# A deformable 3x3 convolution on one core: VectorE's small clear behind every second tile instead of behind each

## The chip, the cores and the metric

The kernel runs on one core of one Trainium2 chip. The metric is the device time of one execution in microseconds (us).

## The reference

The input is `x`, four images of 256 channels by 96 x 96 pixels in float32. A 3x3 convolution (27 output channels) gives, for each pixel and each of nine taps, an x offset, a y offset and a mask value. Each tap is sampled bilinearly at its shifted place, multiplied by its mask, and the nine samples are reduced by a second weight; batch norm and ReLU follow.

```python
om = _conv3x3(x, w_off) + b_off[None, :, None, None]
off_x = om[:, 0:K]
off_y = om[:, K:2 * K]
mask = jax.nn.sigmoid(om[:, 2 * K:3 * K])
...
sy = off_y + ky[None, :, None, None] + gy[None]
sx = off_x + kx[None, :, None, None] + gx[None]
val = jax.vmap(_bilinear_sample)(x, sy, sx)
val = val * mask[:, None]
out = jnp.einsum('nckhw,ock->nohw', val, w.reshape(COUT, CIN, K))
inv = gamma * jax.lax.rsqrt(var + EPS)
out = out * inv[None, :, None, None] + (beta - mean * inv)[None, :, None, None]
return jax.nn.relu(out)
```

## The kernel before, in words

**Tiles.** The pixels are cut into 48 blocks of 8 image rows (12 per image). A block has 768 pixels, which are 6 tiles of 128 pixels, in two groups of three. A block is worked off in 18 steps `s` (two groups times nine taps), each of three tiles `j`: 54 tiles a block, 2592 in all. One tile is one tap of 128 pixels.

**Corner table.** For each image a table in HBM holds, for each padded pixel, its 256 channels and the difference to the row below. PE turns the rows of `x` (L716), ACT copies them to `trow` (L420), DVE takes the row differences (L547, `difference`, four times a block, behind steps 6, 8, 9 and 10), and SP writes the table (L290). This is done 12 blocks ahead, so for the first 36 of the 48 blocks; I call these the turning blocks. The offsets' convolution (L708) runs five blocks ahead, and DVE turns its result into indices and weights by ten small operations (`coordinate`, L561 to L582), one a tile, from step 5 to the first tile of step 8, in 44 of the 48 blocks.

**The tile's path.** POOL issues one indirect DMA a tile (L405): 128 rows of 4 KB from the table into one of 18 slots of `corners` (a ring of six steps of three tiles). It waits only for the semaphore `mixed` of the tile that used the slot 18 tiles ago. When the rows have landed, DVE adds the row differences (`lerp`, L599, 128x512), ACT scales the left half (L444), DVE adds the right half (`mix`, L608, 128x256), PE transposes the result (L742), ACT copies it out (L451), and PE multiplies it by the weights (L755). ACT's L456 and L459 finish a group, and SP stores it (L305).

**DVE's order.** In its loop (L620 to L640) DVE takes for each tile the lerp of the tile three further on, then a `coordinate` operation where there is one, then the mix. `give_way` (L614) writes zeros to a piece of 128x16 of the tile `breath`, which nothing reads; it stands behind the mix wherever no `coordinate` operation stood ahead of it, and not in the last five steps of the last block. `take_block` (L587, L588) stands behind step 3 and `take_offsets` (L537) behind steps 4 and 17.

The order on each engine is written out by hand. The lines that matter:

```python
mix(b, par, s, j)
if not spaced and not (last and s > TRIPLES - RING):
    give_way((TRI * s + j) % 9)
...
pool.wait_ge(mixed, b * (TRIPLES * TRI) + (TRI * s + j + 1))
```

Of the kernel before, what the change touches and what calls it, by code (L numbers as in the profile page):

```python
# [15 lines left out]
TRI = 3  # L16
# [5 lines left out]
TRIPLES = GROUPS * TAPS  # L22
# [3 lines left out]
RING = 6  # L26
# [45 lines left out]
def build(nc, x, w_off, b_off, w, gamma, beta, mean, var, ident_in, sel_in, grid_in, top_in, out):  # L72
# [8 lines left out]
    with ctx:  # L81
# [452 lines left out]
        def _(dve):  # L534
            def take_offsets(a, part, bank):
                dve.wait_ge(om_ready, a * 2 + (part + 1))
                op = nc.vector.tensor_tensor(  # L537
                    om[:, TRI * part:TRI * (part + 1), :],
                    bank[:, GPIX:GPIX + TRI * NOFF].rearrange("p (t n) -> p t n", n=NOFF),
                    grid[:, TRI * part:TRI * (part + 1), :], ALU.add)  # L540
                op.then_inc(z_free, 1)

            def difference(a, par, u):

                dve.wait_ge(xt_free, a * VISITS + (u + 4))
                rows = rows_of(a)
                nc.vector.tensor_tensor(rows[:, 2 * u:2 * u + 2, 1, :], rows[:, 2 * u + 1:2 * u + 3, 0, :],  # L547
                                        rows[:, 2 * u:2 * u + 2, 0, :], ALU.subtract).then_inc(differed, 1)
# [36 lines left out]
            def take_block(b, par):  # L585

                nc.vector.tensor_copy(idx_cur[par][:, :], idx_all[:, ds((b % KEPT) * IDX, IDX)])  # L587
                nc.vector.tensor_copy(wts_cur[par][:, :], wts_all[:, ds((b % KEPT) * WTS, WTS)]).then_inc(cur_ready, 1)  # L588

            def lerp(b, par, s, j):  # L590

                slot, tap, h = (TRIPLES * par + s) % RING, s % TAPS, s // TAPS
                use = (TRIPLES * par + s) // RING + 1
                if s == 0 and j == 0:
                    dve.wait_ge(cur_ready, b + 1)
                dve.wait_ge(gathered[slot][j], (b - par) * (16 * TRIPLES // RING) + 16 * use)
                col = ((TRI * h + j) * FACTORS + WY) * TAPS + tap
                rows = corners[:, slot, j, :].rearrange("p (x d c) -> p x d c", x=2, d=2)
                nc.vector.scalar_tensor_tensor(  # L599
                    rows[:, :, 0, :], rows[:, :, 1, :], wts_cur[par][:, col:col + 1],  # L600
                    rows[:, :, 0, :], ALU.mult, ALU.add).then_inc(lerped, 1)

            def mix(b, par, s, j):

                slot, tap, h = (TRIPLES * par + s) % RING, s % TAPS, s // TAPS
                dve.wait_ge(product, b * (TRIPLES * TRI) + (TRI * s + j + 1))
                col = ((TRI * h + j) * FACTORS + WX1) * TAPS + tap
                nc.vector.scalar_tensor_tensor(  # L608
                    val[s % 2][:, j, :], corners[:, slot, j, 2 * C:3 * C], wts_cur[par][:, col:col + 1],
                    val[s % 2][:, j, :], ALU.mult, ALU.add).then_inc(mixed, 1)  # L610

            def give_way(k):

                nc.vector.memset(breath[:, k, :], 0.0)  # L614

            def stage_b(b):

                par, last = b % 2, b == BLOCKS - 1
                turning, convolving, left = b + BPI < BLOCKS, b + LEAD < BLOCKS, b + LEAD - 1 < BLOCKS
                for s in range(TRIPLES):  # L620
                    for j in range(TRI):
                        if s + 1 < TRIPLES:
                            lerp(b, par, s + 1, j)
                        elif not last:
                            lerp(b + 1, 1 - par, 0, j)
                        step = TRI * (s - COORDS_AT) + j
                        spaced = left and 0 <= step < MATH
                        if spaced:
                            coordinate(b + (LEAD - 1), step)
                        mix(b, par, s, j)  # L630
                        if not spaced and not (last and s > TRIPLES - RING):
                            give_way((TRI * s + j) % 9)
                    if turning and s in DIFF_AT:
                        difference(b + BPI, par, DIFF_AT.index(s))
                    if convolving and s == TAKE_AT:
                        take_offsets(b + LEAD, 0, z_bank[0])
                    if left and s == LATE_TAKE_AT:
                        take_offsets(b + (LEAD - 1), 1, z_bank[1])
                    if s == NEXT_AT and not last:
                        take_block(b + 1, 1 - par)  # L640
# [53 lines left out]
            for b in range(BLOCKS):  # L694
                stage_b(b)
# [188 lines left out]
```

## Time and profile before

| | before |
|---|---|
| median of 3 runs | 3779.83 us (3779.25 to 3782.24) |
| the profiled execution's own time | 3777.97 us |
| its span | 3776.2 us |
| PE, ACT busy | 3469.0 us (92%), 2267.1 us (60%) |
| DVE, POOL busy | 3188.0 us (84%), 2797.3 us (74%) |
| DMA | 1518.59 MB, 402 GB/s over the span |
| granted TensorE clock, mean | 0.993 |

The span is the time from the first to the last recorded instruction; what lies around it is 1.8 us. "Busy" of an engine is the time in which it has an instruction under way. The share of the 16 DMA engines is the time that their packets took, and it can read a little over 1. A step's work on DVE, ACT and PE can stand at another place than the gather that feeds it, since POOL runs ahead.

### The profile page before, as it was taken

What the parts mean: (1) busy time and instruction counts of PE and PEld (TensorE: products, weight loads), DVE (VectorE), ACT (ScalarE), POOL (GpSimd) and SP (SyncE); (2) the same over time, 40 slices, a digit from 0 to 9 for tenths busy, and PEclk for the clock granted to TensorE, in tenths of its full rate; (3) what the DMA queues carried; (4) which work ended last, traced back from release to release, by engine and by line L of the source; (5) the groups of instructions that cost most, each with busy time, mean ns of one, the idle gap of its engine ahead of it and who ended that gap; (6) DMA issues with size and microseconds to landing.
All of it is one profiled execution on the core that took longest, in us unless ns stands there. A gap on an engine that the chain in (4) does not pass through costs nothing.

```text
span 3776.2 us, 50932 instructions
## 1 busy us (share of the span) xinstructions
PE 3469.0 (92%) x14806; PEld 2200.6 (58%) x14806; DVE 3188.0 (84%) x8196; ACT 2267.1 (60%) x4237; POOL 2797.3 (74%) x2600
## 2 busy tenths in 40 slices
PE   8799999999999999999899999999999999999888
PEld 6565555555555555555556655555556566555555
DVE  4788888888888888888888888888888988988887
ACT  4566655665566656666556655656566666666555
POOL 0777777777777777777777777777777777777775
PEclk9899999999999999999999999999999999999999
DMA  9999999999999999999999999999999999999997
GB/s 316 407 411 411 411 411 408 410 410 399 409 399 410 409 406 411 400 404 403 409 410 394 410 411 410 411 392 410 411 408 406 410 410 410 405 409 409 400 404 305
DMA packets 455931, 1518.59 MB, mean 402 GB/s; under 512 B 48073, under 2 KB 73673, under 8 KB 455369
## 3 DMA queue, kind: packets, MB, share of 16 engines
q0 software_dynamic: 373248, 1359.12, 90.1%
q1 hardware_dynamic: 82404, 156.20, 11.4%
q8 instruction: 120, 1.97, 0.2%
q14 instruction: 159, 1.30, 0.1%
HBM read 1399.51 MB, written 115.62 MB: 401 GB/s over the span
## 4 chain that ended last, share of the span: by engine, by line
DMA 44%; issue 24%; DVE 15%; POOL 13%; PE 3%; SPq 1%; ACT 0%; POOLq 0%; ACTq 0%; DVEq 0%
DMA corners<-corner_table,idx_cur 44%; POOL corners L405 13%; DVE corners L599 7%; DVE val L608 6%; PE acc L755 2%; DVE trow L547 1%; SPq L266 1%; DVE corners L547 0%; PE vt L742 0%; DMA corner_table<-trow 0%; DMA corner_table<-corners 0%; PE zo L708 0%; DMA corners<-in_x 0%; ACT corners L505 0%; SPq L290 0%
## 5 line engine op out<-in xcount | busy, mean ns | idle before, releaser
L405 POOL DMA_INDIRECT corners<-corner_table,idx_cur x2592 | 2795.3, 1078 | 947.1 <-issue 813.7
L599 DVE SCALAR_TENSOR_TENSOR corners<-corners,wts_cur 128x512 f32<-128x512 f32 x2592 | 1940.6, 749 | 524.0 <-DMA corners<-corner_table,idx_cur 427.4
L755 PE MATMUL acc<-val_c,w_cko 128*128 128x384 f32 x6912 | 2376.6, 488 | 0.9 <-ACT val_c L451 0.9
L444 ACT ACTIVATE val<-corners,wts_cur 128x256 f32<-128x256 f32 x2592 | 1274.5, 507 | 988.6 <-DVE corners L599 982.3
L755 PEld LDWEIGHTS acc<-val_c,w_cko 128*128 128x128 f32 x6912 | 1259.5, 191 | 720.8 <-issue 18.5
L608 DVE SCALAR_TENSOR_TENSOR val<-corners,wts_cur,val 128x256 f32<-128x256 f32 x2592 | 1237.8, 478 | 4.0 <-ACT val L444 3.7
L742 PE MATMUL vt<-ident,val 128*128 128x128 f32 x5184 | 827.4, 280 | 276.4 <-DVE val L608 273.7
L742 PEld LDWEIGHTS vt<-ident,val 128*128 128x128 f32 x5184 | 604.1, 142 | 593.2 <-DVE val L608 397.7
L451 ACT COPY val_c<-vt 128x768 f32<-128x768 f32 x864 | 690.7, 799 | 325.2 <-PE vt L742 324.5
L708 PE MATMUL xt<-xs,woff_c 128*96 128x384 f32 x528 | 204.5, 484 | 0.0
L708 PE MATMUL zo<-xs,woff_c 128*96 128x384 f32 (+3 forms) x560 | 204.5, 464 | 0.0
L614 DVE MEMSET breath<- 128x16 f32 x2137 | 153.9, 72 | 0.0
L708 PEld LDWEIGHTS zo<-xs,woff_c 128*96 128x96 f32 x560 | 87.5, 163 | 64.1 <-issue 41.1
L708 PEld LDWEIGHTS xt<-xs,woff_c 128*96 128x96 f32 x528 | 83.7, 163 | 65.4 <-issue 42.6
L547 DVE TENSOR_TENSOR trow<-trow 96x512 f32<-96x512 f32 x160 | 106.5, 671 | 17.0 <-ACT trow L505 17.0
L456 ACT ACTIVATE out_sb<-acc,bn_bias,bn_scale 128x384 f32<-128x384 f32 x96 | 64.2, 669 | 72.4 <-PE acc L755 71.9
L459 ACT ACTIVATE out_sb<-acc,bn_bias,bn_scale 128x384 f32<-128x384 f32 x96 | 64.5, 672 | 56.7 <-PE acc L755 56.7
L716 PEld LDWEIGHTS zo<-ident,xs 128*96 128x96 f32 x498 | 59.4, 127 | 46.2 <-issue 27.5
L716 PE MATMUL zo<-ident,xs 128*96 128x128 f32 x498 | 77.4, 273 | 0.0
L420 ACT COPY trow<-zo 96x512 f32<-96x512 f32 (+1 forms) x144 | 76.4, 531 | 0.0
L732 PEld LDWEIGHTS zo<-sel,zc 96*128 96x128 f32 x288 | 39.8, 192 | 14.0 <-issue 7.7
L732 PEld LDWEIGHTS xt<-sel,zc 96*128 96x128 f32 x264 | 36.5, 192 | 11.7
(84 smaller groups left out, 640.1 us busy)
## 6 DMA issues: line engine op xcount, KB each, us to landing
corner_table<-trow SPq DMA_DIRECT2D x40, 1536.0 KB, 14.8
corners<-corner_table,idx_cur POOLq DMA_INDIRECT x2592, 16.4
out<-out_sb SPq DMA_DIRECT2D x96, 384.0 KB, 8.9
xs<-in_x SPq DMA_DIRECT2D x80, 384.0 KB, 8.3
corner_table<-corners SPq DMA_DIRECT2D x8, 1536.0 KB, 9.6
xs<-in_x SPq DMA_DIRECT2D x4, 672.0 KB, 8.8
corners<-in_x SPq DMA_DIRECT2D x3, 768.0 KB, 6.4
trow<-in_L_conv_w SPq DMA_DIRECT2D x2, 1152.0 KB, 13.1
```

The lines of the kernel that those rows point to most:

```text
L405: nc.gpsimd.indirect_dma_start(out=corners[:, slot, j, :], out_offset=None, in_=tables[m], in_offset=bass.IndirectOffsetOnAxis(ap=idx_cur[ ...
L420: nc.scalar.copy(rows_of(a)[:, 2 * v:2 * v + rows, 0, :], bank[0:W, 0:rows, :]).then_inc(xt_free, 1)
L444: nc.scalar.activation(val[s % 2][:, j, :], corners[:, slot, j, 0:C], ACT.Copy, scale=wts_cur[par][:, col:col + 1]).then_inc(product, 1)
L451: nc.scalar.copy(val_c[s % 2][:, :, :], vt[s % 2][:, :, 0:GPIX]).then_inc(evicted, 1)
L547: nc.vector.tensor_tensor(rows[:, 2 * u:2 * u + 2, 1, :], rows[:, 2 * u + 1:2 * u + 3, 0, :], rows[:, 2 * u:2 * u + 2, 0, :], ALU.subtract ...
L599: nc.vector.scalar_tensor_tensor(rows[:, :, 0, :], rows[:, :, 1, :], wts_cur[par][:, col:col + 1], rows[:, :, 0, :], ALU.mult, ALU.add).th ...
L608: nc.vector.scalar_tensor_tensor(val[s % 2][:, j, :], corners[:, slot, j, 2 * C:3 * C], wts_cur[par][:, col:col + 1], val[s % 2][:, j, :], ...
L614: nc.vector.memset(breath[:, k, :], 0.0)
L708: mm = nc.tensor.matmul(bank[0:3 * DXP, at:at + count], woff_c[:, half * 3 + ky, :], rows, start=(k == 0), stop=(k == HALVES * 3 - 1 and n ...
L716: return nc.tensor.transpose(out, row, ident[:, :])
L742: mm = nc.tensor.transpose(vt[s % 2][:, half, j * P:(j + 1) * P], val[s % 2][:, j, half * P:(half + 1) * P], ident[:, :])
L755: mm = nc.tensor.matmul(acc[oh][:, 0:GPIX], w_cko[:, half * TAPS + tap, oh * P:(oh + 1) * P], val_c[s % 2][:, half, :], start=(tap == 0 an ...
```

## The change

The clear of `breath` is left out behind every tile whose number in its block, 3 s + j, is even. Nothing else is touched. On DVE 2137 of these instructions become 1068; the rows of PE, ACT, POOL and SP stay the same, one by one.

```diff
                         mix(b, par, s, j)
-                        if not spaced and not (last and s > TRIPLES - RING):
+                        if not spaced and (TRI * s + j) % 2 and not (last and s > TRIPLES - RING):
                             give_way((TRI * s + j) % 9)
```

The first place is DVE in a turning block, from the last `coordinate` operation (L582, first tile of step 8) to the second tile of step 9. L599 is the lerp, L608 the mix, L547 the row difference. Before:

```order
L599 SCALAR_TENSOR_TENSOR corners<-corners,wts_cur 128x2x256
L582 TENSOR_TENSOR wts_all<-mask,wts_all 128x6x9
L608 SCALAR_TENSOR_TENSOR val<-corners,wts_cur,val 128x256
L599 SCALAR_TENSOR_TENSOR corners<-corners,wts_cur 128x2x256
L608 SCALAR_TENSOR_TENSOR val<-corners,wts_cur,val 128x256
L614 MEMSET breath 128x16
L599 SCALAR_TENSOR_TENSOR corners<-corners,wts_cur 128x2x256
L608 SCALAR_TENSOR_TENSOR val<-corners,wts_cur,val 128x256
L614 MEMSET breath 128x16
L547 TENSOR_TENSOR trow<-trow 96x2x256
L599 SCALAR_TENSOR_TENSOR corners<-corners,wts_cur 128x2x256
L608 SCALAR_TENSOR_TENSOR val<-corners,wts_cur,val 128x256
```

The same piece after the change:

```order
L599 SCALAR_TENSOR_TENSOR corners<-corners,wts_cur 128x2x256
L582 TENSOR_TENSOR wts_all<-mask,wts_all 128x6x9
L608 SCALAR_TENSOR_TENSOR val<-corners,wts_cur,val 128x256
L599 SCALAR_TENSOR_TENSOR corners<-corners,wts_cur 128x2x256
L608 SCALAR_TENSOR_TENSOR val<-corners,wts_cur,val 128x256
L614 MEMSET breath 128x16
L599 SCALAR_TENSOR_TENSOR corners<-corners,wts_cur 128x2x256
L608 SCALAR_TENSOR_TENSOR val<-corners,wts_cur,val 128x256
L547 TENSOR_TENSOR trow<-trow 96x2x256
L599 SCALAR_TENSOR_TENSOR corners<-corners,wts_cur 128x2x256
L608 SCALAR_TENSOR_TENSOR val<-corners,wts_cur,val 128x256
L614 MEMSET breath 128x16
```

The clear between the mix of tile 26 and the row difference is gone. From tile 25 to tile 35 (the end of step 11) there were eleven clears, and now there are six.

The second place is DVE at step 4, up to `take_offsets` (L537), as a piece of the difference:

```order
-L614 MEMSET breath 128x16
-L599 SCALAR_TENSOR_TENSOR corners<-corners,wts_cur 128x2x256
-L608 SCALAR_TENSOR_TENSOR val<-corners,wts_cur,val 128x256
-L614 MEMSET breath 128x16
-L599 SCALAR_TENSOR_TENSOR corners<-corners,wts_cur 128x2x256
-L608 SCALAR_TENSOR_TENSOR val<-corners,wts_cur,val 128x256
-L614 MEMSET breath 128x16
+L599 SCALAR_TENSOR_TENSOR corners<-corners,wts_cur 128x2x256
+L608 SCALAR_TENSOR_TENSOR val<-corners,wts_cur,val 128x256
+L614 MEMSET breath 128x16
+L599 SCALAR_TENSOR_TENSOR corners<-corners,wts_cur 128x2x256
+L608 SCALAR_TENSOR_TENSOR val<-corners,wts_cur,val 128x256
 L537 TENSOR_TENSOR om<-zo,grid 128x81
```

Of step 4's three clears one, that of tile 13, is left.

## Rows read from the trace of the kernel before

**Rows 1.** The page: GB/s in 40 slices; the gathers' queue (packets, MB, share)
```profile
GB/s 316 407 411 411 411 411 408 410 410 399 409 399 410 409 406 411 400 404 403 409 410 394 410 411 410 411 392 410 411 408 406 410 410 410 405 409 409 400 404 305
q0 software_dynamic: 373248, 1359.12, 90.1%
```
**Rows 2.** Groups of instructions: busy, mean ns of one, idle before, releaser
```profile
L405 POOL DMA_INDIRECT corners<-corner_table,idx_cur x2592 | 2795.3, 1078 | 947.1 <-issue 813.7
L599 DVE SCALAR_TENSOR_TENSOR corners<-corners,wts_cur 128x512 f32<-128x512 f32 x2592 | 1940.6, 749 | 524.0 <-DMA corners<-corner_table,idx_cur 427.4
L608 DVE SCALAR_TENSOR_TENSOR val<-corners,wts_cur,val 128x256 f32<-128x256 f32 x2592 | 1237.8, 478 | 4.0 <-ACT val L444 3.7
L614 DVE MEMSET breath<- 128x16 f32 x2137 | 153.9, 72 | 0.0
```
**Rows 3.** Waits of the whole span: us in total, times, longest us
```profile
POOL corners L405 <- DVE val L608: 133.4, 316, 6.7
```
**Rows 4.** POOL's line 405: duration min/median/max ns; landing times
```profile
L405 POOL DMA_INDIRECT corners<-corner_table,idx_cur x2592: 932/972/3456, 96.3 to 3743.7; - x200
DMA to landing us min/median/max: 8.7/16.4/20.8
```
**Rows 5.** Timeline of DVE, block 20, steps 8 and 9: start, us, instruction
```profile
1696.41 0.47 DVE L608 SCALAR_TENSOR_TENSOR val<-corners,wts_cur,val 128x256 f32<-128x256 f32 x1
1696.80 0.74 DVE L599 SCALAR_TENSOR_TENSOR corners<-corners,wts_cur 128x512 f32<-128x512 f32 x1
1697.47 0.47 DVE L608 SCALAR_TENSOR_TENSOR val<-corners,wts_cur,val 128x256 f32<-128x256 f32 x1
1697.89 0.07 DVE L614 MEMSET breath<- 128x16 f32 x1
...
1702.43 0.07 DVE L614 MEMSET breath<- 128x16 f32 x1
```
**Rows 6.** Timeline of POOL beside it
```profile
1696.48 2.27 POOL L405 DMA_INDIRECT corners<-corner_table,idx_cur  x1 [0.30 <-issue]
...
1701.97 0.93 POOL L405 DMA_INDIRECT corners<-corner_table,idx_cur  x1 [0.30 <-issue]
```
**Rows 7.** Windows of block 20 (steps 5-7, 8-11, 12-16): us, busy, clock, DMA share, GB/s
```profile
1683.80:1695.62 11.82, 11.13 (x50) 7.10 (x50) 11.79 (x29) 7.66 (x16) 9.08 (x10) 1.00 1.03 409
1695.62:1711.57 15.95, 15.36 (x64) 9.74 (x65) 15.21 (x40) 10.91 (x21) 12.90 (x11) 1.00 1.03 409
1711.57:1737.22 25.65, 21.25 (x89) 12.94 (x88) 17.56 (x46) 12.68 (x24) 20.10 (x19) 1.00 1.03 412
```
**Rows 8.** Line 405 in steps 8-11 of block 24, then in steps 12-16
```profile
L405 POOL DMA_INDIRECT corners<-corner_table,idx_cur x8: 937/2044/2269, 2006.7 to 2020.5; - x8
DMA to landing us min/median/max: 10.4/11.5/12.7
L405 POOL DMA_INDIRECT corners<-corner_table,idx_cur x21: 933/937/2228, 2020.5 to 2047.1; - x21
```
**Rows 9.** Windows, line 599 alone: all of blocks 20, 24 and 38
```profile
1663.68:1740.98 77.30, 40.36 (x54) 1.00 1.03 411
1974.26:2051.93 77.67, 40.32 (x54) 0.98 1.01 391
3046.89:3118.62 71.73, 40.56 (x54) 1.00 1.03 410
```
**Rows 10.** Windows: part of block 24's steps 8-11, and the kernel's end
```profile
2015.00:2019.00 4.00, 4.00 (x22) 2.69 (x21) 4.00 (x11) 3.33 (x7) 3.39 (x3) 1.00 0.81 266
3750.00:3754.00 4.00, 3.63 (x16) 2.13 (x15) 3.71 (x7) 2.23 (x4) 0.00 (x0) 1.00 0.18 72
3754.00:3758.00 4.00, 3.73 (x18) 2.36 (x17) 3.69 (x7) 2.23 (x4) 0.00 (x0) 1.00 0.06 26
```
**Rows 11.** Timeline of DVE at the kernel's end
```profile
3754.93 0.75 DVE L599 SCALAR_TENSOR_TENSOR corners<-corners,wts_cur 128x512 f32<-128x512 f32 x1
3756.19 0.75 DVE L599 SCALAR_TENSOR_TENSOR corners<-corners,wts_cur 128x512 f32<-128x512 f32 x1
```

## The prediction

> **What bounds the kernel now.** I read the page's slices first. DMA moves 399 to 411 GB/s in nearly every slice between the first and the last, with no quieter stretch that lasts [rows 1]. POOL's gathers carry 1359.12 MB in 2592 pieces, 0.524 MB each, which is 1.28 us at 410 GB/s. So a block of 54 gathers can't take less than 69 us. A turning block takes 77.30 us and block 38, which writes no table, 71.73 us [rows 9]; the rest is table, input and output. Then the groups: DVE has 524.0 us of idle time ahead of its lerps, 427.4 of it for gathers to land [rows 2]. DVE waits for DMA; DMA does not wait for DVE. The bound is DMA.
>
> The third view is how far POOL is ahead. A gather lands 16.4 us after its issue in the median [rows 4]; at 1.28 us each that is some 12 to 13 gathers under way. POOL itself is far less idle than its 74% tells. A gather takes it 1078 ns in the mean and the gap behind it 0.30 us [rows 2, 6], so 2592 x 1.38, some 3580 us, of its 3647 us from first to last issue [rows 4], and 133.4 us are waits for a free slot [rows 3]. Its shortest gather takes 932 ns; the 146 ns between that and the mean, 378 us in all, are what the clear is about.
>
> The fourth view is DVE's and POOL's timeline side by side. At 1696.48 POOL starts a gather while DVE has just begun a mix (1696.41). DVE goes mix, lerp, mix with no clear between, and the gather ends at 1698.75, after 2.27 us, 0.86 us behind the clear that starts at 1697.89 [rows 5, 6]. The gather at 1701.97 finds a clear at 1702.43 and ends after 0.93 us. So POOL is held while DVE's two-input operations follow each other closely, and a clear or a pause of DVE lets it in.
>
> **The change, part by part.** It removes 1069 clears on DVE. At 72 ns each [rows 2] that is 77 us of DVE time. Nothing of it reaches the end: where DVE waits for a landing, it waits that much longer (the cover is the 427.4 us). If DVE were the bound, the 77 us would come off in full. No transfer, no wait and no other engine's instruction changes.
>
> What it costs lies with POOL. Two kinds of stretch must be kept apart.
>
> Where DVE waits for landings, each tile has a pause ahead of its lerp. A tile takes DVE 0.749 + 0.478 us, less the 0.17 us by which the instructions overlap (two mixes without a clear between start 1.06 us apart [rows 5]), against 1.28 us for its data. Without the clear the pause is longer, so POOL is let in once a tile as before. I take zero. In block 20's steps 12 to 16, DVE is busy 17.56 of 25.65 us and POOL issues 19 [rows 7].
>
> Where DVE has extra work it runs without pauses: step 4, and from step 5 to step 11 of a turning block. DVE is busy 11.79 of 11.82 us in steps 5 to 7 and 15.21 of 15.95 us in steps 8 to 11 [rows 7]. In steps 5 to 7 no clear stands before or after the change, and POOL issues 10 in 11.82 us there: the small coordinate operations let it in. The change bites in tiles 25 to 35, where eleven clears become six. Now POOL issues 11 gathers there in block 20 and 8 in block 24 [rows 7, 8]. If each pause-free pair of tiles lets in one gather, six to seven remain: up to four lost in a block like 20, one or two in a block like 24. Each lost gather is 1.28 us off the lead. Step 4 may cost half a gather more.
>
> What a thinner lead costs can be read from block 24, which had by chance what the change will bring to all. POOL's gathers there took 2044 ns in the median, eight in steps 8 to 11, and they landed after 10.4 to 12.7 us, where the median of all is 16.4 [rows 4, 8]. The sixteen DMA engines were busy only 0.81 at 2015 to 2019 [rows 10] and the block moved 391 GB/s, not 411. Yet it took 77.67 us, against 77.30 for block 20 [rows 9]: 5% less bandwidth, 0.5% more time. The reason stands at the end of the kernel. The last gather is issued at 3743.7 [rows 4]; from 3754 to 3758 the DMA share is 0.06, one sixteenth, so one engine works alone, while DVE's lerps still start 1.26 us apart, as landings come [rows 10, 11]. One engine is behind the others by several gathers and sets the pace; the others can run dry without cost as long as that one has a backlog. In block 24 its gathers still took at least 10.4 us. The least that a gather took at all is 8.7 us [rows 4].
>
> And the lead comes back. In steps 12 to 16 POOL of block 24 issued 21 gathers in 26.26 us, block 20's 19 in 25.65 [rows 7, 8], and these steps are 15 tiles: other transfers take 8 us a block (77.3 less 69) in which POOL can gain 8 / 1.24 = 6 gathers, 1.24 us being its shortest cycle (932 ns and the gap).
>
> **The sum.** Per turning block I take between 0 and 0.37 us (block 24 less block 20). Times 36 blocks that is 0 to 13 us. I take 5, nearer to the lower end, since part of block 24's 0.37 is in its neighbours' scatter too, and since only some blocks would come to be as thin. The blocks after 36 cost nothing: they have no row differences, so their pauses stay. 3777.97 + 5 = 3783 against the profiled execution; the median of the runs is 1.9 us above that execution, so 3784 to 3785. I forecast 3784 us, no change that can be measured: about 0.2% (7.6 us) is what a measurement of this kernel can tell.
>
> **A rule against the trace.** The 2.27 us row says that a two-input operation in SBUF holds up POOL's issue, and that a boundary between two of them need not let it in. The Trainium skill ("SBUF — State Buffer", "Who interferes with whom") says such an operation contends only with a GpSimd instruction that reads SBUF, and infers that descriptor generation needs the write side, so that it is free. By that rule the clears do nothing and leaving them out costs exactly 0; the trace disagrees for this instruction, by 2.27 us against 0.93, and my sum doesn't use it.
>
> **The rivals.**
>
> *POOL becomes the bound (slower).* Place: tiles 25 to 35 of each turning block. If POOL loses more there than it can win back in the rest of the block, the lead shrinks from block to block until it is gone, and then every gather that is lost costs its 1.28 us. The room is what decides: 133.4 us of slot waits over 48 blocks are 2.8 us a block, two gathers, plus what POOL's other waits give back. With four lost, two a block remain uncovered in blocks like 20, and none to speak of in blocks like 24; one uncovered gather a block is 36 x 1.28 = 46 us, less the first 8 or so that the lead of 12 pays (10 us): 3784 + 36 = 3820 us. Two would be 3865. For it: POOL is the second busiest resource, and 0.30 + 0.932 us is only 4% under the 1.28 us of the data. Also, if clears matter in paused stretches too, it comes sooner. Against it: block 24's lead recovered from its thinnest place by itself, since 21 gathers went out in the next 26 us. A milder form, in which each turning block costs 0.37 to 1 us, gives 3793 to 3816.
>
> *DVE's time comes back (faster).* Where DVE runs without a pause, each clear taken out lets it free slots sooner. In steps 8 to 11 of 36 blocks that is 5 x 72 ns x 36 = 13 us at most: 3767 us. Against it: POOL waits for a slot only 133.4 us in all, and hardly there, and each landing of the ring is paced by DMA. With 77 us of DVE on the path it would be 3703, which the 427.4 us of waits exclude.
>
> *The clears do nothing.* If a pause or any boundary lets POOL in as a rule and the row of 2.27 us is an exception, the time is 3780 us. That is within the forecast's case. That the change doesn't do what it says can be left out: the order of DVE's instructions shows 1068 clears.
>
> **How the numbers follow.** No change, by a lead that gets thinner or by clears that do nothing: 0.52. Slower: 0.41, most of it between 3790 and 3825. Faster: 0.07. The range is 3774 to 3822: below it lie the faster case's far half, above it the slower case with more than one uncovered gather a block, together about 0.2. The likeliest case's own range is 3774 to 3787.
>
> **What would show it.** Right: clears x1068; L405's mean up from 1078 to some 1130 to 1200 ns, with more gathers of 2 us and over in steps 8 to 11; median landing down from 16.4 to 13 to 15 us; GB/s dips to 390 and below in more blocks, while a turning block still takes 77.3 to 77.8 us; slot waits of 133.4 us nearly gone; DVE's wait for landings up by about the 77 us. Wrong: POOL's slot waits at zero with landings at 9 us or less for whole blocks, and turning blocks of 78.5 us or more, would be the slower rival; a time under 3772 would mean that DVE's clears were on the path, or that the shortest way of POOL got shorter without them.

## The result, and the profile after

| | before | after |
|---|---|---|
| median (20 runs each) | 3780.41 us | 3773.25 us |
| lowest to highest | 3774.69 to 3785.29 | 3766.87 to 3778.49 |
| ratio, 95% interval | | 0.9982 (0.9976 to 0.9989) |
| the profiled execution's span | 3776.2 us | 3773.2 us |

The change makes the kernel 7.2 us faster, 0.18%. Its interval doesn't reach 1, so there is a change, though its size is just inside the 0.2% that I had called no change. The forecast was 3784 us and its range began at 3774, so it missed by size and by sign. A second set of runs gave 0.9981 (0.9972 to 0.9990).

The first view is the page of the changed kernel: span, the engines' busy time (us, share, instructions), GB/s in 40 slices, and the queue q14, which carries pieces of the engines' programs (count of pieces, MB, share).

```profile
span 3773.2 us, 49863 instructions
PE 3462.5 (92%) x14806; PEld 2199.9 (58%) x14806; DVE 3167.0 (84%) x7127; ACT 2264.5 (60%) x4237; POOL 2792.9 (74%) x2600
...
GB/s 316 381 411 411 410 412 411 410 409 407 408 394 411 410 410 411 406 409 403 406 410 394 411 411 411 410 407 409 408 409 403 410 410 410 407 410 410 400 405 309
...
q14 instruction: 150, 1.23, 0.1%
```

The groups of instructions answer to [rows 2], the waits to [rows 3], and the landing times to [rows 4].

```profile
L405 POOL DMA_INDIRECT corners<-corner_table,idx_cur x2592 | 2791.0, 1077 | 948.2 <-issue 819.2
L599 DVE SCALAR_TENSOR_TENSOR corners<-corners,wts_cur 128x512 f32<-128x512 f32 x2592 | 1943.0, 750 | 539.3 <-DMA corners<-corner_table,idx_cur 433.3
L608 DVE SCALAR_TENSOR_TENSOR val<-corners,wts_cur,val 128x256 f32<-128x256 f32 x2592 | 1238.4, 478 | 7.6 <-ACT val L444 7.1
L614 DVE MEMSET breath<- 128x16 f32 x1068 | 76.9, 72 | 0.0
```

```profile
POOL corners L405 <- DVE val L608: 129.0, 293, 6.6
...
L405 POOL DMA_INDIRECT corners<-corner_table,idx_cur x2592: 932/972/3501, 99.9 to 3740.7; - x200
...
DMA to landing us min/median/max: 6.3/16.4/20.7
```

The reader is to see that POOL does not notice the change. Its gather takes 1077 ns in the mean, where [rows 2] have 1078; it waits 129.0 us for slots, where [rows 3] have 133.4; the median landing is 16.4 us in both. Gathers of 2 us and over number 128, where the kernel before had 127. The gathering itself is shorter: 3740.7 less 99.9 is 3640.8 us, against 3647.4 in [rows 4]. And one small row moved with the clears: q14 has 150 pieces, where the page of before has this:

```profile
q14 instruction: 159, 1.30, 0.1%
```

1069 instructions fewer, nine pieces fewer. 1.30 MB in 159 pieces is 8 KB a piece.

### The profile page after: what moved, and what is told of

It is laid out like the page before. It is cut to its first block, busy times and chain, and to the rows that moved or that the text cites. A ratio compares the mean times of both kernels' runs of the same rounds, so it can differ in the third digit from the quotient of the medians.

```text
span 3773.2 us, 49863 instructions
## 1 busy us (share of the span) xinstructions
PE 3462.5 (92%) x14806; PEld 2199.9 (58%) x14806; DVE 3167.0 (84%) x7127; ACT 2264.5 (60%) x4237; POOL 2792.9 (74%) x2600
## 4 chain that ended last, share of the span: by engine, by line
DMA 45%; issue 23%; DVE 14%; POOL 14%; PE 3%; SPq 1%; ACT 0%; POOLq 0%; ACTq 0%; DVEq 0%
DMA corners<-corner_table,idx_cur 44%; POOL corners L405 14%; DVE corners L599 7%; DVE val L608 5%; PE acc L755 2%; DVE trow L547 1%; DMA corner_table<-corners 1%; PE vt L742 1%; DVE corners L547 0%; SPq L266 0%; DMA corner_table<-trow 0%; PE xt L708 0%; DMA corners<-in_x 0%; SPq L290 0%; ACT corners L505 0%
## 5 line engine op out<-in xcount | busy, mean ns | idle before, releaser
L405 POOL DMA_INDIRECT corners<-corner_table,idx_cur x2592 | 2791.0, 1077 | 948.2 <-issue 819.2
L599 DVE SCALAR_TENSOR_TENSOR corners<-corners,wts_cur 128x512 f32<-128x512 f32 x2592 | 1943.0, 750 | 539.3 <-DMA corners<-corner_table,idx_cur 433.3
L608 DVE SCALAR_TENSOR_TENSOR val<-corners,wts_cur,val 128x256 f32<-128x256 f32 x2592 | 1238.4, 478 | 7.6 <-ACT val L444 7.1
L547 DVE TENSOR_TENSOR trow<-trow 96x512 f32<-96x512 f32 x160 | 107.4, 677 | 19.9 <-ACT trow L505 19.9
L614 DVE MEMSET breath<- 128x16 f32 x1068 | 76.9, 72 | 0.0
## 6 DMA issues: line engine op xcount, KB each, us to landing
corners<-corner_table,idx_cur POOLq DMA_INDIRECT x2592, 16.4
```

Of the source, the lines that this page charges most:

```text
L405: nc.gpsimd.indirect_dma_start(out=corners[:, slot, j, :], out_offset=None, in_=tables[m], in_offset=bass.IndirectOffsetOnAxis(ap=idx_cur[ ...
L599: nc.vector.scalar_tensor_tensor(rows[:, :, 0, :], rows[:, :, 1, :], wts_cur[par][:, col:col + 1], rows[:, :, 0, :], ALU.mult, ALU.add).th ...
L608: nc.vector.scalar_tensor_tensor(val[s % 2][:, j, :], corners[:, slot, j, 2 * C:3 * C], wts_cur[par][:, col:col + 1], val[s % 2][:, j, :], ...
```

## The experiments

After the result I had two theories. *Each clear costs*: by DVE's time, or by the loading of its instruction. *POOL is held* was the forecast's. All medians are of five or more runs; ratios have 95% intervals.

### How many clears, and where

**The control**, the changed kernel unedited:

> The changed kernel once more, as the control of this set of runs. All theories: 0.18% faster than before, 3773 us, within 0.1%. It leaves nothing out.

3773.09 us, ratio 0.9981 (0.9972 to 0.9990). The gain repeats.

**No clear at all.**

```diff
-                        if not spaced and not (last and s > TRIPLES - RING):
-                            give_way((TRI * s + j) % 9)
```

> No clear at all (2137 fewer than before, twice what the change takes out). Theory 'POOL is held' (the forecast's): without any clear POOL's mean goes over 1150 ns, more than 200 of its gathers take 2 us or more (127 before), landings come at 12 us or less, and the time is 3790 us or more. Theory 'each clear costs' (its share of DVE's time or of the instructions' loading, about 3.3 ns a clear net): twice the change's gain, 3766 us, with POOL's durations as before. Only the unread tile breath is affected.

3765.24 us, ratio 0.9962 (0.9949 to 0.9976): twice the change's gain. Its rows for POOL's line, landings, and q14:

```profile
L405 POOL DMA_INDIRECT corners<-corner_table,idx_cur x2592 | 2760.2, 1065 | 974.1 <-issue 864.1
...
DMA to landing us min/median/max: 6.2/17.0/20.7
...
q14 instruction: 142, 1.16, 0.1%
```

POOL is a little quicker without any clear (1065 ns), and its lead no thinner (17.0 us). Of its gathers 85 take 2 us or more, where the forecast's theory wanted over 200. So "POOL is held for want of clears" falls. Its timelines show how I had misread [rows 5, 6]. First DVE, then POOL, at the same place of a block, behind the last `coordinate` operation (L582), in the kernel without clears (start, us, instruction):

```profile
1233.18 0.20 DVE L582 TENSOR_TENSOR wts_all<-mask,wts_all 128x54 f32<-128x54 f32 x1
1233.31 0.47 DVE L608 SCALAR_TENSOR_TENSOR val<-corners,wts_cur,val 128x256 f32<-128x256 f32 x1
1233.70 0.74 DVE L599 SCALAR_TENSOR_TENSOR corners<-corners,wts_cur 128x512 f32<-128x512 f32 x1
1234.36 0.47 DVE L608 SCALAR_TENSOR_TENSOR val<-corners,wts_cur,val 128x256 f32<-128x256 f32 x1
1234.76 0.74 DVE L599 SCALAR_TENSOR_TENSOR corners<-corners,wts_cur 128x512 f32<-128x512 f32 x1
```

```profile
1233.38 2.26 POOL L405 DMA_INDIRECT corners<-corner_table,idx_cur  x1 [0.30 <-issue]
```

The gather starts 0.07 us into a mix and takes 2.26 us, as in [rows 6]. There it ended 0.86 us behind a clear, here 0.88 us behind the start of the lerp at 1234.76, with no clear in the program. In both kernels it ended 0.81 us behind the end of the second mix (1697.94 there, 1234.83 here). The kernel without clears has one more such gather where DVE has nothing to do behind that mix:

```profile
160.55 0.48 DVE L608 SCALAR_TENSOR_TENSOR val<-corners,wts_cur,val 128x256 f32<-128x256 f32 x1
160.95 0.75 DVE L599 SCALAR_TENSOR_TENSOR corners<-corners,wts_cur 128x512 f32<-128x512 f32 x1
161.61 0.48 DVE L608 SCALAR_TENSOR_TENSOR val<-corners,wts_cur,val 128x256 f32<-128x256 f32 x1
171.96 0.75 DVE L599 SCALAR_TENSOR_TENSOR corners<-corners,wts_cur 128x512 f32<-128x512 f32 x1 [9.87 <-DMA corners<-corner_table,idx_cur]
```

```profile
160.69 2.21 POOL L405 DMA_INDIRECT corners<-corner_table,idx_cur  x1 [0.30 <-issue]
```

It ends at 162.90, again 0.81 us behind the end of the second mix (162.09). So it is the end of that mix that goes with POOL's release, whether a clear, a lerp or nothing follows; the clear only stood beside it. That POOL is held beside two-input operations is still so; that clears are what frees it is not.

**Two clears where there was one.**

```diff
                             give_way((TRI * s + j) % 9)
+                            give_way((TRI * s + j + 4) % 9)
```

> Two clears wherever before has one (4274). Theory 'each clear costs', linear: 2137 more clears at 3.3 ns net, some 7 to 14 us slower than before, 3787 to 3794 us. Theory 'POOL is held': more openings for POOL, its long gathers fewer than 127, the time the same as before or less. Only the unread tile breath is affected.

3798.97 us, ratio 1.0046 (1.0032 to 1.0060): 19 us slower, over the 7 to 14 us that were expected. q14 has 176 pieces. Gathers of 2 us and over number 144, not fewer than 127, which is a second miss of the theory that clears let POOL in.

**As many clears as before, at the places of the change.**

```diff
-                        if not spaced and not (last and s > TRIPLES - RING):
+                        if not spaced and (TRI * s + j) % 2 and not (last and s > TRIPLES - RING):
                             give_way((TRI * s + j) % 9)
+                            give_way((TRI * s + j + 4) % 9)
```

> Two clears behind each odd tile and none behind the even ones: 2136 clears, as many as before, at the places of the change. If their number (DVE's time and the instructions' loading) costs, the change's gain is gone: 3780 us. If their places do it (the openings behind even tiles), the time is that of the change: 3773 us. Only the unread tile breath is affected.

3781.42 us, ratio 1.0004 (0.9995 to 1.0013). The gain is gone: the number decides and not the place. Its single profiled execution had a span of 3772.1 us, so one profile alone could have misled here.

### DVE's time, or the instructions themselves

**An instruction that writes nothing, in place of each clear.**

```diff
-                            give_way((TRI * s + j) % 9)
+                            dve.sem_inc(let_go, 1)
```

> Each of the 2137 clears is replaced by an increment of the semaphore let_go, which nothing waits for: as many DVE instructions to load as before, with no data written and little of DVE's time. Theory 'loading' (each 8 KB piece of instructions in queue q14 costs about 1 us of the gathers' pace): 159 pieces as before, 3780 us. Theory 'DVE's time' (72 ns a clear): most of the gain of leaving all clears out, 3765 to 3769 us. The unread tile breath is no longer written.

3778.69 us, ratio 1.0000 (0.9992 to 1.0009), 159 pieces. Without any clear, but with as many instructions, nothing is gained.

**A clear that takes longer.**

```diff
-        breath = sb("breath", [P, 9, 16])
+        breath = sb("breath", [P, 9, 80])
...
-                nc.vector.memset(breath[:, k, :], 0.0)
+                nc.vector.memset(breath[:, k % 5:k % 5 + 5, :], 0.0)
```

> Each clear is 128x80 instead of 128x16: the same 2137 instructions at the same places, each with about twice the time on DVE, as much as the doubled clears took. Theory 'loading': 159 pieces, no change, 3780 us. Theory 'DVE's time': like the doubled clears, 3795 to 3799 us. Only the unread tile breath is affected.

3780.51 us, ratio 1.0001 (0.9993 to 1.0010). Its rows of the groups, and q14:

```profile
L599 DVE SCALAR_TENSOR_TENSOR corners<-corners,wts_cur 128x512 f32<-128x512 f32 x2592 | 1918.5, 740 | 424.6 <-DMA corners<-corner_table,idx_cur 381.8
L614 DVE MEMSET breath<- 128x80 f32 x2137 | 267.1, 125 | 0.0
...
q14 instruction: 159, 1.30, 0.1%
```

A clear takes 125 ns and not 72, so 113 us of DVE time were added at the same places, more than the 77 us that the change removes; DVE's idle time ahead of its lerps shrank from 524.0 to 424.6 us and the time stayed. DVE's time is off the path. The two kernels together say that what costs is the number of DVE's instructions.

### Whose instructions

**4272 instructions on SP**, at the head of each block's work.

```diff
             def pass_block(b):
 
+                for _ in range(89):
+                    sp.sem_inc(let_go, 1)
```

> The kernel before, with 89 increments of the semaphore let_go on SP at the head of each block, 4272 in all, where SP waits anyway; DVE and POOL are as before. Theory 'loading': 4272 more instructions of 64 bytes are 273 KB, 33 pieces more in q14 if SP's instructions come the same way; at 1 us each some 30 us slower, 3805 to 3815 us. Theory 'DVE's time': no change, 3780 us.

3779.24 us, ratio 0.9998 (0.9990 to 1.0007), although q14 went to 192 pieces. The theory of loading as it stood wanted some 30 us more, so it missed: not every piece costs.

**Without POOL's increments**, and no clears.

```diff
-                                pool.sem_inc(let_go, 1)
...
-                        if not spaced and not (last and s > TRIPLES - RING):
-                            give_way((TRI * s + j) % 9)
```

> No clear, and without POOL's 2592 increments of let_go (one ahead of each gather, which nothing waits for; the wait stays). Theory 'loading', if POOL's instructions come the same way: 142 less some 20 pieces, 15 to 20 us faster than without clears alone, 3745 to 3750 us. Theory 'DVE's time': as without clears, 3765 us, unless POOL's shorter cycle (305 ns gap now) changes its lead. Only the unread tile breath is affected.

3766.57 us, ratio 0.9962 (0.9950 to 0.9974), with 122 pieces: the same as without clears alone, and not the 3745 to 3750 us of the theory of loading. The trace has 2546 instructions fewer on POOL, which are the 20 pieces fewer. POOL's pieces are free as well.

At this point the theory was narrowed to DVE's own pieces. A piece holds 128 instructions if one has 64 bytes (8 KB / 64), and the trace bears that out: of the 156 pieces that the profile of before shows once the gathers are under way, 124 are loaded when DVE, ACT or POOL stands within a few instructions of the same count modulo 128 (55, 44 and 41 of them, some for two engines at once). So most pieces can be put down to an engine.

Each gather leaves 16 landing marks in the trace, and it has landed with the last of them. I take the time of four landings. Behind the 42 pieces of before that were DVE's alone it is 6.42 us in the mean, and 5.57 us where it is taken 5.2 us earlier. Behind 31 pieces of ACT's it is 5.98 us (earlier 6.32), behind 31 of POOL's 5.71 us (earlier 5.57); the standard errors of the three are 0.16, 0.25 and 0.17 us. The kernel without clears has it more cleanly: 5.73 us behind 36 pieces of DVE's, where it is 5.12 us earlier.

One such place in the profile of before is the timeline of DVE's lerps around 3181, and the program pieces that the DMA view counts between 3180.6 and 3182:

```profile
3178.87 0.75 DVE L599 SCALAR_TENSOR_TENSOR corners<-corners,wts_cur 128x512 f32<-128x512 f32 x1
3180.15 0.75 DVE L599 SCALAR_TENSOR_TENSOR corners<-corners,wts_cur 128x512 f32<-128x512 f32 x1
3181.43 0.75 DVE L599 SCALAR_TENSOR_TENSOR corners<-corners,wts_cur 128x512 f32<-128x512 f32 x1
3183.68 0.75 DVE L599 SCALAR_TENSOR_TENSOR corners<-corners,wts_cur 128x512 f32<-128x512 f32 x1 [1.08 <-DMA corners<-corner_table,idx_cur]
3184.96 0.75 DVE L599 SCALAR_TENSOR_TENSOR corners<-corners,wts_cur 128x512 f32<-128x512 f32 x1
```

```profile
q14 instruction: 1, 0.01, 1.5%
```

The lerps come every 1.28 us, then one comes after 2.25 us because its gather landed late, and then the pace is 1.28 us again: 0.97 us are lost, and the lerps that follow don't make them up. A piece of ACT's at 3119.6, in the same view of the same kernel, leaves the pace alone:

```profile
3118.63 0.75 DVE L599 SCALAR_TENSOR_TENSOR corners<-corners,wts_cur 128x512 f32<-128x512 f32 x1
3119.91 0.75 DVE L599 SCALAR_TENSOR_TENSOR corners<-corners,wts_cur 128x512 f32<-128x512 f32 x1
3121.20 0.75 DVE L599 SCALAR_TENSOR_TENSOR corners<-corners,wts_cur 128x512 f32<-128x512 f32 x1
3122.48 0.75 DVE L599 SCALAR_TENSOR_TENSOR corners<-corners,wts_cur 128x512 f32<-128x512 f32 x1
```

```profile
q14 instruction: 1, 0.01, 1.0%
```

The marks also tell where the delay sits. Through most of the kernel before, the last of a gather's 16 marks is late by itself: it comes 2.5 to 3.6 us behind the 15th in the median up to 3000 us, 7.9 us between 3000 and 3700, and 8.7 us at the end. Around another piece of DVE's, at 3622.7, the lerps jump as well:

```profile
3621.07 0.75 DVE L599 SCALAR_TENSOR_TENSOR corners<-corners,wts_cur 128x512 f32<-128x512 f32 x1
3622.36 0.75 DVE L599 SCALAR_TENSOR_TENSOR corners<-corners,wts_cur 128x512 f32<-128x512 f32 x1
3624.59 0.75 DVE L599 SCALAR_TENSOR_TENSOR corners<-corners,wts_cur 128x512 f32<-128x512 f32 x1 [1.07 <-DMA corners<-corner_table,idx_cur]
```

The last marks there come at 3622.25 and then 3624.49, while the 15th marks (of later gathers) go on at 3621.44, 3622.72, 3623.99 and 3625.27, 1.28 us apart. The late mark comes 0.10 us ahead of the late lerp, so DVE waited for the gather and not for its own program. In the kernel without clears, four 15th marks take 5.22 us behind DVE's 36 pieces and 5.16 us earlier, where the last marks went from 5.12 to 5.73 us. So a piece of DVE's delays the mark that was last already, and the other fifteen next to nothing.

Three kernels then tested the price forwards, with 0.96 us a piece.

**4274 more instructions on DVE that write nothing.**

```diff
                             give_way((TRI * s + j) % 9)
+                            dve.sem_inc(let_go, 1)
+                            dve.sem_inc(let_go, 1)
```

> The kernel before, with two increments of let_go behind each of the 2137 clears on DVE: 4274 more instructions, no data written. Theory 'DVE's loading' (a piece of 8 KB holds 128 instructions of 64 bytes; each piece of DVE's delays the landings once by 0.96 us): 33 pieces more, 192 in q14, 32 us slower, 3812 us. If only writing instructions counted, 3780 us.

3813.25 us, ratio 1.0077 (1.0063 to 1.0091), against 3782.12 us of before in the same set: 31.1 us slower.

**Five increments a step on ACT.**

```diff
                 act.wait_ge(transposed, t1)
+                for j in range(5):
+                    act.sem_inc(let_go, 1)
```

> The kernel before, with five increments of let_go on ACT at each step, 4320 in all. Theory 'DVE's loading': 34 pieces more in q14, but not DVE's, so no change, 3780 us. If any engine's pieces counted, 3812 us.

3781.62 us, ratio 0.9998 (0.9989 to 1.0007). The program came out with 3456 more instructions on ACT, four a step and not five, which are the 27 pieces more below; 34 were expected. At DVE's price they would have cost 26 us.

**Five increments a step on PE**, 4320 in all.

```diff
                 t1 = b * TRIPLES + s + 1
+                for j in range(5):
+                    pe.sem_inc(let_go, 1)
                 pe.wait_ge(evicted, t1)
```

> The kernel before, with five increments of let_go on PE at each step, 4320 in all. Theory 'DVE's loading': some 17 pieces of 16 KB more in q8, no change, 3780 us, within 0.2% for the time that PE spends on them. If PE's pieces counted as DVE's do, 3795 us or more.

3782.16 us, ratio 0.9999 (0.9990 to 1.0008).

The queue rows of the three, in this order (DVE, ACT, PE; the last has q8 too, which carries PE's pieces):

```profile
q14 instruction: 192, 1.57, 0.1%
```

```profile
q14 instruction: 186, 1.52, 0.1%
```

```profile
q8 instruction: 136, 2.23, 0.2%
q14 instruction: 159, 1.30, 0.1%
```

33 pieces more for DVE cost 31 us; 27 more for ACT, 33 for SP and 16 double-sized ones for PE cost nothing.

On one scale: DVE's instructions against the kernel before of the same set, divided by 128, and the difference of the medians.

| kernel | DVE's pieces | us | us a piece |
|---|---|---|---|
| no clear | -16.7 | -14.4 | 0.86 |
| no clear, no increments on POOL | -16.7 | -13.3 | 0.80 |
| the change | -8.4 | -7.2 | 0.86 |
| the change again | -8.4 | -6.5 | 0.78 |
| pairs; increments; longer clears | 0 | +1.8; -1.2; +0.6 | |
| more on SP; on ACT; on PE | 0 | -0.7; -0.5; 0.0 | |
| two clears | +16.7 | +19.3 | 1.16 |
| two increments more | +33.4 | +31.1 | 0.93 |

## Why the prediction was wrong, point by point

**"The bound is DMA."** Right. The gathers' landings set the time, and DVE's time does not: 113 us more of it changed nothing.

**"Nothing of it reaches the end ... No transfer ... changes."** This step failed. It priced an instruction by its time on the engine alone. A DVE instruction is also 64 bytes that a DMA must bring, and 128 of them make one piece, which delays the landings by 0.9 us. 1069 / 128 = 8.4 pieces at 0.86 to 0.97 us is 7 to 8 us; 7.2 were measured. The row that could have told stands on the page of before, q14 with 159 pieces, and the jump of 0.97 us at 3181 stands in its trace. I had seen that the bound was DMA and asked only what was late next, not what else the same engines carry.

**The term of 0 to 13 us for a thinner lead, taken as 5.** No run shows it. The forecast's signs were L405 at 1130 to 1200 ns, landings at 13 to 15 us and slot waits nearly gone; they came out at 1077 ns, 16.4 us and 129.0 us, and with no clear at all the lead was no thinner (17.0 us). The error is in the reading of one pair of timelines: the clear at 1697.89 was taken as the cause of what the end of the mix beside it did. A kernel without clears shows the same gather, of 2.26 us.

**That DVE's wait for landings would grow by 77 us.** It grew from 427.4 to 433.3 us, and all idle time ahead of the lerps from 524.0 to 539.3. DVE's busy time fell by 21.0 us only (3188.0 to 3167.0), as most of a clear's 72 ns lies over its neighbours, as the timeline ahead of the forecast showed, where a mix ends 0.05 us behind the start of its clear [rows 5].

**The rivals.** POOL as the bound is refuted: no run without clears lost anything. "DVE's time comes back", at 3767 us, named the right sign, with a cause that two runs refute: increments in the place of clears gain nothing, longer clears lose nothing. "The clears do nothing", at 3780 us, was right on POOL and missed the loading. Of the Trainium skill's inference ("SBUF — State Buffer", "Who interferes with whom") that descriptor generation needs the write side, the forecast said that the trace disagrees, by 2.27 us against 0.93. The trace still shows POOL held beside two-input operations, 2.26 us without a clear in the program. But the same section has a DVE instruction with two SBUF inputs contend with a GpSimd instruction that reads SBUF, and L405 reads its indices, `idx_cur`, from there. With that sentence the 2.26 us would agree, and the forecast took the instruction for one that doesn't read; no run here separates the two. What it drew from the inference, that leaving clears out costs POOL nothing, is what was measured.

**Block 24.** That 5% less bandwidth cost 0.5% of time, with one DMA engine setting the pace, agrees with what came out: the last landing mark of a gather is late by itself, and it is the one that DVE's pieces delay.

**What stays open.** Why DVE's pieces delay landings and the other engines' don't. That they travel on the DMA engine that lags is what the landing marks speak for, as the last mark slips and the 15th doesn't; but the marks carry no engine's name, and no run moved the pieces to another engine, so it isn't shown directly. Nor is it shown why 8 KB cost 0.9 us, where their own packets in q14 take 0.32 us in the median. The two-clears kernel lies above the line by 3 to 5 us, but its interval, 12 to 23 us, holds the 14 to 16 us of the line.

## What to carry to other kernels

Where DMA is the bound, an instruction can have a second price, its bytes: compare the instruction queues' counts between versions, and look for a pace of landings that jumps once per piece. Dead instructions on an engine off the path are not free until that has been looked at; here those of one engine cost about 7 ns each and those of four others nothing. A clear that stands beside the end of another instruction proves nothing about which of them let a waiting engine in; leave it out and look at the same place. The fastest version run is the one without any clear, 3765.24 us, 0.9962 of before.

## What the runs showed of the hardware

- A piece of DVE's program (8 KB in q14, 128 instructions) delays the landings of a saturated stream of gathers by 0.8 to 1.2 us; 27 pieces of ACT's, 20 of POOL's and 33 of SP's in the same queue, and 16 of PE's in q8, changed the time by nothing that 0.1% can tell.
- A gather issued 0.07 us into a mix, a DVE operation with two SBUF inputs, took 2.26 us, across the two boundaries of mix, lerp and mix, and ended 0.81 us behind the end of the second mix, whether a clear, a lerp or nothing stood there; 932 ns is the shortest.
- From 3754 to 3758 the DMA share was 0.06 while gathers landed every 1.26 us [rows 10, 11], and at the end the last of a gather's 16 landing marks came 8.7 us behind the 15th, against 2.5 to 3.6 us up to 3000: one DMA engine can lag behind the other fifteen by several gathers for much of a kernel, while the mean DMA share reads 1.03 [rows 9].
